# Routing with fewer instructions on VectorE, its denominators on ScalarE, its counts ahead of the next sums

### What does this kernel compute?

```python
logits = jnp.clip(xf @ router_w.T, -CLAMP, CLAMP)
top_v, top_i = jax.lax.top_k(logits, K)               # K = 2 of E = 8
m = jnp.max(top_v, axis=-1, keepdims=True)
ev = jnp.exp(top_v - m)
top_p = ev / (jnp.sum(ev, axis=-1, keepdims=True) + 1e-12)
experts = top_i.reshape(-1)
weights = top_p.reshape(-1)
oh = (experts[:, None] == jnp.arange(E)[None, :]).astype(jnp.int32)
pos = jnp.take_along_axis(jnp.cumsum(oh, axis=0) - 1, experts[:, None], axis=1)[:, 0]
C = max(1, math.ceil(T * K * CAP_FACTOR / E))
kept = pos < C
slot = jnp.where(kept, experts * C + pos, E * C)
buf = jnp.zeros((E * C + 1, D), x.dtype).at[slot].set(xf[tokens])
```

### What does the change do?

The experts' numbers are used as they come from the search (unsigned integers), without a cast. hits gets a fifth row, which holds the counts of the groups before, so that one sum over five rows gives the counts for the next group. e_gap + 1 + 1e-12 is computed by ScalarE right after its exponential. The reciprocal is written into the rows themselves, and the last addition writes the slot numbers as integers. On TensorE, the counts of group g-1 stand ahead of the sums over tokens of group g+2.

```diff
         logits = sb("logits", [P, GT, E])
         top = sb("top", [P, GT, 8])
         top_i = sb("top_i", [P, GT, 8], u32)
-        expert = sb("expert", [P, GT, TOPK])
         onehot = sb("onehot", [P, GT, TOPK, E])
-        hits = two("hits", [P, GT, E], bf16)
-        hit_sum = sb("hit_sum", [P, E])
-        hits_before = two("hits_before", [P, E], bf16)
+
+        hits = two("hits", [P, GT + 1, E], bf16)
         gap = sb("gap", [P, GT])
         e_gap = sb("e_gap", [P, GT])
         masked = sb("masked", [P, GT, TOPK, E])
...
             eng.memset(ident[:, :], 0.0)
+            eng.memset(one[:, :], 1.0 + 1e-12)
...
             def gap_exp(i, q, r):
                 eng.wait_ge(s["gap_ready"], grp(i, q, r))
                 eng.wait_ge(s["routed"], grp(i, q, r) - 1)
-                eng.activation(e_gap[:, :], gap[:, :], ACT.Exp).then_inc(s["gap_exp"], 1)
+                eng.activation(e_gap[:, :], gap[:, :], ACT.Exp).then_inc(s["gap_risen"], 1)
+                eng.wait_ge(s["gap_risen"], i * GPB + q + 1 + NG * r)
+                eng.activation(den[:, :], e_gap[:, :], ACT.Identity, bias=one[:, 0:1]).then_inc(s["gap_exp"], 1)
 
             def experts(r):
                 def copy_rows(i, n):
...
                 eng.wait_ge(s["gap_exp"], grp(i, q, r) - 1)
                 chain(ins)
                 eng.tensor_tensor(gap[:, :], top[:, :, 1], top[:, :, 0], ALU.subtract).then_inc(s["gap_ready"], 1)
-                chain(eng.tensor_copy(expert[:, :, :], top_i[:, :, 0:TOPK]))
-                chain(eng.tensor_tensor(onehot[:, :, :, :].rearrange("p j k e -> p (j k) e"),
-                                        over(iota_e[:, :], 1, GT * TOPK),
-                                        over(expert[:, :, :].rearrange("p j k -> p (j k)"), 2, E), ALU.is_equal))
+                chain(eng.tensor_tensor(onehot[:, :, :, :], over(over(iota_e[:, :], 1, TOPK), 1, GT),
+                                        over(top_i[:, :, 0:TOPK], 3, E), ALU.is_equal))
                 eng.wait_ge(s["pos_ready"], grp(i, q, r) - 1)
-                eng.tensor_tensor(hits[p][:, :, :], onehot[:, :, 0, :], onehot[:, :, 1, :], ALU.add)\
+                eng.tensor_tensor(hits[p][:, 0:GT, :], onehot[:, :, 0, :], onehot[:, :, 1, :], ALU.add)\
                    .then_inc(s["hits_ready"], 1)
                 eng.wait_ge(s["hits_ready"], grp(i, q, r))
-                chain(eng.tensor_reduce(hit_sum[:, :], hits[p][:, :, :].rearrange("p j e -> p e j"), AX.X, ALU.add))
-                chain(eng.tensor_tensor(hits_before[1 - p][:, :], hits_before[p][:, :], hit_sum[:, :], ALU.add))
+                with nc.allow_low_precision("whole numbers up to 32"):
+                    chain(eng.tensor_reduce(hits[1 - p][:, GT, :], hits[p][:, :, :].rearrange("p j e -> p e j"), AX.X,
+                                            ALU.add))
 
             def weigh(chain, i, q, r):
                 p = q % 2
                 eng.wait_ge(s["gap_exp"], grp(i, q, r))
-                chain(eng.tensor_scalar(den[:, :], e_gap[:, :], 1.0, 1e-12, ALU.add, ALU.add))
-                chain(eng.reciprocal(prob[:, :], den[:, :]))
-                eng.tensor_copy(xf[p][:, :, WEIGHT], prob[:, :])
-                eng.tensor_tensor(xf_twin[p][:, :, WEIGHT], e_gap[:, :], prob[:, :], ALU.mult)
+                chain(eng.reciprocal(xf[p][:, :, WEIGHT], den[:, :]))
+                eng.tensor_tensor(xf_twin[p][:, :, WEIGHT], e_gap[:, :], xf[p][:, :, WEIGHT], ALU.mult)
 
             def place(chain, i, q, r):
                 p, bk = q % 2, bank[6]
...
                                         over(bk[:, 0:GT * E].rearrange("p (j e) -> p j e", e=E), 2, TOPK), ALU.mult))
                 chain(eng.tensor_reduce(pos[:, :, :], masked[:, :, :, :], AX.X, ALU.add))
                 eng.tensor_scalar(far[:, :, :], pos[:, :, :], float(CAP), FAR, ALU.is_ge, ALU.mult)
-                chain(eng.scalar_tensor_tensor(slot[:, :, :], expert[:, :, :], float(CAP), pos[:, :, :],
+                chain(eng.scalar_tensor_tensor(slot[:, :, :], top_i[:, :, 0:TOPK], float(CAP), pos[:, :, :],
                                                ALU.mult, ALU.add))
-                chain(eng.tensor_tensor(slot[:, :, :], slot[:, :, :], far[:, :, :], ALU.add))
-
-                eng.tensor_copy(scatter_at[p][:, :].rearrange("p (j k) -> p j k", k=TOPK), slot[:, :, :])\
-                   .then_inc(s["routed"], 1)
+                eng.tensor_tensor(scatter_at[p][:, :].rearrange("p (j k) -> p j k", k=TOPK), slot[:, :, :],
+                                  far[:, :, :], ALU.add).then_inc(s["routed"], 1)
 
             def experts(r, once=None):
                 def low_rows(i, n):
...
                 p, bk = q % 2, bank[6]
 
                 eng.wait_ge(s["hits_ready"], grp(i, q, r))
-                rows = hits[p][:, :, :].rearrange("p j e -> p (j e)")
+                rows = hits[p][:, 0:GT, :].rearrange("p j e -> p (j e)")
                 eng.matmul(bk[:, 0:GT * E], before[:, :], rows, start=True, stop=False, skip_group_check=True)
                 for n in range(1, GT):
                     eng.matmul(bk[:, n * E:GT * E], ones[:, 0:P], rows[:, 0:(GT - n) * E],
                                start=False, stop=False, skip_group_check=True)
                 eng.matmul(bk[:, 0:GT * E].rearrange("p (j e) -> p j e", e=E), ones[:, 0:P],
-                           over(hits_before[p][:, :], 1, GT), start=False, stop=True,
+                           over(hits[p][:, GT, :], 1, GT), start=False, stop=True,
                            skip_group_check=True).then_inc(s["pos_ready"], 1)
 
             def experts(r):
...
                 if now:
                     spread(*row(g))
                     add(*row(g), 6)
+                if late:
+                    count(*row(g - 1), 1)
                 if g + 2 in ALL:
                     turn_z(*row(g + 2))
-                if late:
-                    count(*row(g - 1), 1)
                 if now:
                     add(*row(g), 7)
             experts(1)
```

More of the change, by code:

```diff
@@ L86, in hybrid_block @@
         minus_half = sb("minus_half", [P, GT])
+        one = sb("one", [P, 1])
         iota_e = sb("iota_e", [P, E])
@@ L188, in hybrid_block @@
         den = sb("den", [P, GT])
-        prob = sb("prob", [P, GT])
         w12_sb = two("w12_sb", [P, 2 * F])
@@ L223, in hybrid_block @@
             "var_r", "rstd_r", "xf_ready", "xf_copied", "ids_ready", "xfT_ready", "xfT_copied", "logits_ready",
-            "hits_ready", "gap_ready", "gap_exp", "pos_ready", "routed",
+            "hits_ready", "gap_ready", "gap_risen", "gap_exp", "pos_ready", "routed",
             "w_high", "w_split", "xbT_ready", "xbT_copied", "xbT_high", "xbT_low", "g_ready", "u_ready", "silu_ready", "hid_ready",
@@ L467, in _ @@
                 eng.memset(v_one[n][:, :, C:C + 1], 1.0)
-            eng.memset(hits_before[0][:, :], 0.0)
+            eng.memset(hits[0][:, GT, :], 0.0)
             eng.iota(iota_e[:, :], pattern=[[1, E]], base=0, channel_multiplier=0,
@@ L881, in conv_consts @@
                 if step == 9:
-                    eng.memset(hits_before[0][:, :], 0.0).then_inc(s["consts"], 1)
+                    eng.memset(hits[0][:, GT, :], 0.0).then_inc(s["consts"], 1)
                     eng.wait_ge(s["consts"], 1)
```

### What does the profiler show before the change?

How to read it: one execution, slowest core, us unless ns; L and a number is a source line. 1 busy time by engine, 2 the same in 40 slices (tenths; PEclk the granted TensorE clock), 3 DMA queues, 4 the chain that set the end, 5 groups by cost and what they waited for, 6 DMA issues and landing times. The chain is left out here.

```text
span 1003.7 us, 15721 instructions
## 1 busy us (share of the span) xinstructions
PE 777.6 (77%) x5281; PEld 615.7 (61%) x5296; DVE 648.3 (65%) x1574; ACT 320.1 (32%) x688; POOL 572.4 (57%) x477
## 2 busy tenths in 40 slices
PE   3767662399999995687887878879651699999992
PEld 2656552399999995343443434434311699999992
DVE  4778776458454552478998999999872255555541
ACT  1322111244444441323414324233121344444440
POOL 5236677258877776111163734636365467777773
PEclk9978555599999998788887979979875799999997
DMA  9993121234555433640414415135003244444434
GB/s 201 229 219 92 56 64 55 73 39 91 96 92 88 90 41 57 149 95 1 105 34 94 104 34 117 44 83 121 17 30 105 63 80 85 86 85 84 85 35 102
DMA packets 106242, 85.87 MB, mean 86 GB/s; under 512 B 12545, under 2 KB 89729, under 8 KB 106113
## 3 DMA queue, kind: packets, MB, share of 16 engines
q1 hardware_dynamic: 79040, 66.02, 27.3%
q0 software_dynamic: 27136, 19.02, 14.2%
HBM read 47.72 MB, written 39.39 MB: 87 GB/s over the span
## 5 line engine op out<-in xcount | busy, mean ns | idle before, releaser
L560 POOL DMA_INDIRECT resid<-yb,send_at x160 | 251.7, 1573 | 92.6 <-DVE yb L1055 48.1
L1385 PE MATMUL bank<-xbT_hi,w_lo 128*128 128x256 f32 x640 | 196.0, 306 | 4.7 <-DVE xbT_lo L1036 4.5
L1387 PE MATMUL bank<-xbT_hi,w_hi 128*128 128x256 f32 x640 | 182.5, 285 | 0.0
L1386 PE MATMUL bank<-xbT_lo,w_hi 128*128 128x256 f32 x640 | 182.4, 285 | 0.0
L1045 DVE TENSOR_TENSOR hid<-silu_g,bank 128x512 f32<-128x512 f32 x160 | 109.7, 686 | 95.0 <-PE bank L1387 67.2
L1410 PE MATMUL bank<-w_sb,hid 128*128 128x128 f32 x1280 | 155.6, 275 | 0.0
L711 ACT ACTIVATE silu_g<-bank 128x512 f32<-128x512 f32 x160 | 94.2, 589 | 177.2 <-PE bank L1387 176.9
L1181 DVE TENSOR_TENSOR arena_w<-taps,arena 128x2048 f32<-128x2048 f32 x64 | 145.8, 2284 | 7.1 <-ACT arena L774 5.4
L1410 PEld LDWEIGHTS bank<-w_sb,hid 128*128 128x128 f32 x1280 | 149.8, 192 | 0.0
L522 POOL DMA_INDIRECT slots<-xf,scatter_at x64 | 95.9, 1498 | 73.3 <-DVE scatter_at L1028 52.4
L1385 PEld LDWEIGHTS bank<-xbT_hi,w_lo 128*128 128x128 f32 x640 | 123.7, 193 | 6.5 <-DVE xbT_lo L1036 5.1
(11 more groups left out here) (174 smaller groups left out, 1209.2 us busy)
## 6 DMA issues: line engine op xcount, KB each, us to landing
taps<-ci_pad SPq DMA_DIRECT2D x56, 257.5 KB, 5.6
slots<-arena_w SPq DMA_DIRECT2D x16, 650.0 KB, 12.4
xb<-slots SPq DMA_DIRECT2D x16, 650.0 KB, 6.8
w_sb<-w12T SPq DMA_DIRECT2D x16, 512.0 KB, 3.8
w_sb<-w3T SPq DMA_DIRECT2D x16, 256.0 KB, 4.1
resid<-X SPq DMA_DIRECT2D x16, 256.0 KB, 2.3
resid<-yb,send_at POOLq DMA_INDIRECT x160, 3.3
taps<-ci_pad SPq DMA_DIRECT2D x8, 257.0 KB, 8.0
```

The lines of the kernel that those rows point to most:

```text
L560: eng.indirect_dma_start(resid[r], bass.IndirectOffsetOnAxis(send_at[b][:, t:t + 1], 0), yb[b][:, t, :], None, compute_op=ALU.add).then_in ...
L1385: eng.matmul(to, ws[1], xs[0], start=True, stop=False)
L1386: eng.matmul(to, ws[0], xs[1], start=False, stop=False)
L1387: return eng.matmul(to, ws[0], xs[0], start=False, stop=True)
```

### What were the times without the change?

| | us |
|---|---|
| median of three executions | 1004.72 (1004.65 to 1007.6) |
| the profiled execution | 1005.55 |
| its span | 1003.7 |
| PE busy | 777.6 (77%) |
| DVE (VectorE) busy | 648.3 (65%) |
| POOL (GpSimd) busy | 572.4 (57%) |
| ACT (ScalarE) busy | 320.1 (32%) |
| mean granted TensorE clock | 0.855 of full speed |

### What was predicted before the run?

VectorE was taken to set the pace in the convolution stage's routing (busy 24.75 of 25 us). 1004.7 - 10 - 1.5 - 2.5 = 990.7 us, raised to 992.5 for new waits; range 986 to 1000.

### Did it help?

Run time went down by 1.7%.

The kernel after took 988.74 us (987.84 to 990.34, four executions), the kernel before 1005.31 us: a ratio of 0.9832, with a 95% interval of 0.9814 to 0.985, 16.6 us faster. In a later session the kernel after took 987.61 us against 1004.8. The profiled execution took 988.75 us, its span is 987.0.

The account below looks back on a forecast made before the run.

Parts of the forecast that it names:

- Counts ahead of the sums: Convolution stage: VectorE idled 5.5 us for the counts; counting ahead of the next sums should save about 1.5 us.
- Instructions in the convolution stage: Convolution routing: 1.55 us a group from dropped instructions, 0.87 of it the denominator, less 0.3 returning at far; 10 us.
- Attention stage: Attention-stage routing: 0.9 us in each of three groups, less what GpSimd's rate takes back; 2.5 us in all.
- The cap: Attention stage: only early groups can gain, as by the seventh VectorE waits 2.27 us for a scatter.
- ScalarE's extra instruction costs nothing in its gap: ScalarE, convolution routing: some 0.2 us and a hand-over fall between e_gap ready at 628.15 and its use at 629.60.
- Slower because TensorE stands at the counts: Late hits delay sums, ci and taps' transfers 1 us a group, denominator's delay moves to far; 1009 us, slower 0.03.
- New waits for TensorE and GpSimd: End of the sum: some of the gain goes into these waits, so 990.7 us became 992.5.

### Why was the prediction right in its total and wrong in three of its terms?

The forecast was 992.5 us (986 to 1000), the kernel took 988.74. The direction and the stages held. That the range held the time was in part luck: of the two terms of the convolution stage one was too large and one too small, and their sum, 11.5 us, met a measured 11.0. The term of the attention stage was too small, the waits taken off at the end did not show, and about 1.4 us came in stretches where nothing was forecast.

The main cause of the 16.6 us is that VectorE, which sets the pace where rows are routed beside the convolution (24.75 busy us of 25), lost both work and a wait. Two experiments share it out: with only VectorE's instructions changed (the denominator on ScalarE included) the kernel took 995.72 us, 9.0 less than before; with only the counts moved ahead of the sums over tokens it took 1001.24, 3.5 less; both together 988.74.

- **Counts ahead of the sums: forecast 1.5 us, too small.** VectorE had waited 5.5 us for the counts in three groups of the convolution stage, because the counts stood behind sums over tokens. Those sums took 4.43, 3.74 and 3.74 us there, with TensorE's granted clock at 0.53 to 0.64; in the two other groups, at 0.81 and 1.00, they took 2.94 and 2.39 us and VectorE did not wait. The forecast let most of the wait stay, and gave no reason. With the order alone changed all 5.5 us were gone, and the stretch between the first and last slot numbers of the stage shrank by 5.2 us. With only the instructions changed the wait grew to 7.2 us, so the order was worth about 7 us on top of them. The trace before said as much: hits was written at 542.75, the counts began at 549.12, and only their place in TensorE's list kept them back.
- **Instructions in the convolution stage: forecast 10 us, too large.** Of it, 0.87 us a group was credited to the denominator, whose mean of 831 ns held a delay of 1.07 us in five groups, and 0.3 us was taken off for a part that would come back at far. It came back earlier and nearly whole: the product into xf_twin went from 0.16 to 1.02 us in the same five groups, and far was not delayed (0.17). A group that had not waited for counts gained 0.87 us, not 1.25, and with the instructions alone changed the whole stretch shrank by 4.4 us. With the denominator put back on VectorE, den took 1.23 us in those five groups and xf_twin 0.17 again; with GpSimd's addition to X left out, xf_twin took 0.17 in all eight. So the delay belongs to the addition, and falls on the first of den, xf_twin and far that comes behind the big product. The reciprocal between them ran in its usual 0.17 us. Taking the addition away made the stage only 1.6 us shorter, not 3.4, as VectorE then waited 0.89 and 1.27 us for a product that stands behind sums over tokens of 3.66 and 4.61 us, at a granted clock of 0.65 and 0.50.
- The Trainium skill, "SBUF — State Buffer", section "Who interferes with whom", says that VectorE instructions with two inputs in SBUF contend with a GpSimd instruction that reads SBUF, and that one SBUF input outside the 2-port modes does not. The traces agree: xf_twin has two SBUF inputs and was held for 0.86 us, the reciprocal has one and was not. By that rule the delay could have been placed at once: on xf_twin, the first such instruction, and not on far. den and far have one SBUF input and were held too (1.23 us and, once in the attention stage, 1.84), so by that rule only its exception, the 2-port modes, can cover them; no trace here shows the mode of an instruction.
- **Attention stage: forecast 2.5 us, measured 4.3** from the first to the last group's slot numbers, and 3.8 at the last scatter's start (182.93 to 179.10). The forecast counted the instructions, and not how long GpSimd's addition of the projection's bias, with the short rstd_r just ahead of it, holds one of them in each of three groups: den at 1.18 us, hits_before at 1.90 and far at 1.84 before; after, xf_twin at 1.01 and 1.61 and one pass of center at 1.58 instead of 1.11. Against their undisturbed times these are 4.4 us of holding before and 2.8 after. That GpSimd's work is what holds them was not tested in this stage; it is read from the times, which end together. The cap was as said: the first three periods between groups gained 6.8 us, the other four gave 2.5 back, and in the kernel after VectorE waits 2.35 us for a scatter as early as the fourth group.
- **ScalarE's extra instruction costs nothing in its gap: held.** The denominator is ready at 540.48 and used at 541.20.
- **Slower because TensorE stands at the counts: did not happen.** The counts start at 538.81, and the sums behind them at 540.15, when z and not the counts allows it; in all five such groups the sums start 0.1 us behind z.
- **New waits for TensorE and GpSimd, 1.8 us: not seen as such.** The big products' idle time went from 1.7 to 2.1 us.

Open: why the denominator's move to ScalarE is worth 6 us. With it alone put back on VectorE the kernel took 994.55 and 994.03 us instead of 988.74 and 987.61, and the instruction and the longer delay explain 2.6 to 2.9 us, read from the two routing stretches. Most of the rest was lost where the instructions are the same and TensorE ran at its lower clock: in one execution 1.8 us over the first group's gate products (granted clock 0.55 against 1.00), in the other 2.1 us over the second group's and 1.4 us from 40 to 48 us. What brings the lower clock there with this program is not known.

### What carries over to other kernels?

When the engine that sets the pace waits for a short piece of work that stands behind a long one in another engine's list, and its input has long been ready, moving it ahead can be worth the whole wait (here 5.2 of 5.5 us), and more once the pacing engine is faster: look at every such row before counting instructions. Ask too when the long work is at its longest: in the kernel before the wait stood only where the clock was low. A small instruction whose busy time is several times its usual one is being held; taking it away hands the delay to the next instruction that needs the same port, so credit only the undisturbed time. What is saved on the pacing engine can come back as a wait on the next engine, as it did when GpSimd's addition was left out. Two changes to one path should be tested apart and together: here 5.2 and 4.4 us alone were 11.0 us together.

### What did the runs show of the hardware?

**GpSimd gets in between two back-to-back VectorE instructions.** Its addition of 512 elements takes 1.26 us undisturbed. In the convolution stage it was issued while VectorE's product of 2048 elements ran, and took 2.67 us: it waited for the product (627.39 + 2.29 = 629.68) and then held the next VectorE instruction until 630.81. The Trainium skill, "SBUF — State Buffer", section "Who interferes with whom", says of VectorE's 2-port modes that whoever issues first gets the shared port pair for the whole instruction and that the other blocks fully. Here a product with two SBUF inputs behaves so: these traces show both turns of it, and that the pacing engine pays the second.

**What the lower clock costs depends on who waits for TensorE.** The same eight matmuls of the sums over tokens took 2.39 us at a granted clock of 1.00 and 4.43 us at 0.53. In the kernel before VectorE waited for counts behind the long ones; with the counts ahead of them it did not. With GpSimd's addition left out VectorE was early enough to wait 0.89 and 1.27 us for another product behind sums of 3.66 and 4.61 us.

**Time and mean granted clock go together in some programs and not in others.** The kernel with the order alone changed ran ten times: at a mean clock of 0.869 and 0.870 it took 998.45 and 997.44 us, at 0.853 and 0.855 it took 1001.5, 1003.25 and 1004.72. A straight line through the ten gives 3.3 us for 0.01 of clock, one through the fifteen executions of the kernel before 5.6. The five executions with the instructions alone changed do not show it (995.23 us at 0.857, 996.73 at 0.867), nor do the nine with the denominator back on VectorE, which all lie between 0.854 and 0.861. The programs differ too: the mean over executions is 0.8595 and 0.858 for the kernel before, 0.861 with either part of the change alone, 0.867 and 0.8685 for the kernel after, 0.857 and 0.860 with the denominator back on VectorE, 0.855 without the addition. By the two slopes the higher clock of the kernel after would stand for 2.5 to 6 us of the 16.6 (an estimate: 0.0075 to 0.0105 of clock), a part that cannot simply be added to the causes above, as the mean holds stretches where nobody waits for TensorE. Why one program gets more of the clock than another stays open.

**Integers cost VectorE nothing here.** onehot compared against unsigned integers takes 0.22 us as it did against floats, and scatter_at, written as integers by the addition itself, 0.17, like the addition and the cast before it.
